# Second attention layer: the reciprocal of the running sums by a guess on VectorE and Newton steps on GpSimd

## The diff under test

The reciprocal on VectorE is replaced. VectorE makes a first guess of 1/csum by integer arithmetic on the bits of csum, directly after the pc multiply of the pair before. GpSimd then does three Newton steps, c = c * (2 - csum * c), each as three tensor-tensor operations of 128 x 512, with a wait on a semaphore between them. They are placed in GpSimd's pair loop ahead of `gain_power` of the same index.

```diff
+    RECIPROCAL_BITS = 0x7EF311C3
...
+        newton = view(T)
+        twos = view(T)
...
@@ GpSimd
+            nc.gpsimd.memset(twos, 2.0).then_inc(twos_set, 1)
+
+            def invert_sum(it):
+                pool.wait_ge(cinv_guessed, it + 1)
+                pool.wait_ge(twos_set, 1)
+                for n in range(3):
+                    if n:
+                        pool.wait_ge(newton_ready, it * 8 + 3 * n)
+                    nc.gpsimd.tensor_tensor(newton, csum, cinv, ALU.mult).then_inc(newton_ready, 1)
+                    pool.wait_ge(newton_ready, it * 8 + 3 * n + 1)
+                    nc.gpsimd.tensor_tensor(newton, twos, newton, ALU.subtract).then_inc(newton_ready, 1)
+                    pool.wait_ge(newton_ready, it * 8 + 3 * n + 2)
+                    nc.gpsimd.tensor_tensor(cinv, cinv, newton, ALU.mult).then_inc(cinv_ready if n == 2 else newton_ready, 1)
+
...
                 with pool.Fori(0, PAIRS) as p:
+                    invert_sum(b * PAIRS + p)
                     gain_power(b * PAIRS + p)
@@ VectorE
-            def inverse_sum(it):
+            def guess_inverse(it):
                 dve.wait_ge(csum_ready, 2 * it + 2)
                 dve.wait_ge(pc_ready, primed(it))
-                nc.vector.reciprocal(cinv, csum).then_inc(cinv_ready, 1)
+                nc.vector.tensor_scalar(cinv.bitcast(i32), csum.bitcast(i32), -1, RECIPROCAL_BITS, ALU.mult,
+                                        ALU.add).then_inc(cinv_guessed, 1)
...
                 dve.wait_ge(pv_turned, it + 1)
                 nc.vector.tensor_tensor(pc, ps[:, 4, :], cinv, ALU.mult).then_inc(pc_ready, 1)
+                if nxt:
+                    guess_inverse(it + 1)
                 dve.wait_ge(pv_ready, it + 1)
...
                     nc.vector.tensor_tensor(am[:, h], ps[:, 2 + h, :].rearrange("p (a t) -> p a t", t=TOK), mask_head,
                                             ALU.mult).then_inc(b_masked, 1)
-                if nxt:
-                    inverse_sum(it + 1)
...
-            inverse_sum(0)
+            guess_inverse(0)
```

More of the change, by code:

```diff
@@ L190, in build_program @@
             q_done k_done s_done vg_done q_ready k_ready s_clipped e_ready vg_read gate_ready
-            a_done a_masked k_turned e_turned ktok_ready etok_ready csum_ready cinv_ready
+            a_done a_masked k_turned e_turned ktok_ready etok_ready csum_ready cinv_ready cinv_guessed newton_ready twos_set
             dv_done statek_ready statev_ready ok_done okn_ready ok_turned top_ready shifted_ready
@@ L208, in build_program @@
          s_done, vg_done, q_ready, k_ready, s_clipped, e_ready, vg_read, gate_ready, a_done, a_masked,
-         k_turned, e_turned, ktok_ready, etok_ready, csum_ready, cinv_ready, dv_done, statek_ready,
+         k_turned, e_turned, ktok_ready, etok_ready, csum_ready, cinv_ready, cinv_guessed, newton_ready, twos_set, dv_done, statek_ready,
          statev_ready, ok_done, okn_ready, ok_turned, top_ready, shifted_ready, pv_ready, total_ready,
```

## What the kernel has to compute

```python
s = clip(x @ Ws, -32, 32)                    # T x 64 per head
z = cumlogsumexp(s, axis=T)
g = exp(concat(z[:1], z[:-1]) - z)           # decay of the state
p = exp(s - z)                               # weight of the new token
hk = hk * g_t + k_t (x) p_t;  ok_t = q_t . hk
pv = softmax(ok, axis=slots)
hv = hv * g_t + p_t (x) v_t;  ov_t = pv_t . hv
o = ov * rsqrt(mean(ov**2) + 1e-5) * g_norm * silu(x @ Wg)
y = o @ Wo
```

## Baseline

| quantity | value |
|---|---|
| median of 3 runs | 1285.06 us (1281.7 to 1285.12) |
| the profiled execution | 1285.31 us, span 1283.3 us |
| TensorE matmul (PE) busy | 1139.2 us, 89% |
| VectorE (DVE) busy | 907.3 us, 71% |
| ScalarE (ACT) busy | 524.9 us, 41% |
| GpSimd (POOL) busy | 88.2 us, 7% |
| RECIPROCAL, line 891, 32 times | 107.0 us, 3343 ns each |
| mean granted TensorE clock | 0.958 |

### Its profile

How to read it: one execution, slowest core, us unless ns; L and a number is a source line. 1 busy time by engine, 2 the same in 40 slices (tenths; PEclk the granted TensorE clock), 3 DMA queues, 4 the chain that set the end, 5 groups by cost and what they waited for, 6 DMA issues and landing times.

```text
span 1283.3 us, 23397 instructions
## 1 busy us (share of the span) xinstructions
PE 1139.2 (89%) x8763; PEld 703.6 (55%) x8776; DVE 907.3 (71%) x1729; ACT 524.9 (41%) x1305; POOL 88.2 (7%) x61
## 2 busy tenths in 40 slices
PE   5767988965799999899999999999999997989997
PEld 3522233332366665766665766665856665836664
DVE  3875577777588888478888478888478887275554
ACT  3686887844233333133334133334124332123332
POOL 1100000000301010001010001010000100000000
PEclk9889999977799999999999999999999998889999
DMA  1411002010200000000000000000000003000000
GB/s 65 186 34 62 30 1 74 2 58 0 83 1 1 0 0 18 2 1 1 0 0 17 2 1 1 0 0 1 1 2 1 0 0 119 1 17 1 33 33 33
DMA packets 7406, 28.24 MB, mean 22 GB/s; under 512 B 1584, under 2 KB 2096, under 8 KB 6448
## 3 DMA queue, kind: packets, MB, share of 16 engines
q1 hardware_dynamic: 7344, 27.35, 5.8%
HBM read 21.05 MB, written 2.10 MB: 18 GB/s over the span
## 4 chain that ended last, share of the span: by engine, by line
issue 78%; DVE 9%; PE 8%; ACT 2%; DMA 1%; POOL 1%; POOLq 0%; DVEq 0%; ACTq 0%; SPq 0%
PE ps L1155 2%; PE ps L1212 2%; PE ps L1145 1%; PE ps L1179 1%; DVE region_b_sb L728 1%; ACT region_b_sb L432 1%; PE ps L1195 1%; DMA region_b_sb<-in_w_ff 1%; DVE region_a_sb L753 1%; DMA region_b_sb<-in_w_out 1%; DVE region_b_sb L746 1%; DVE x_sb L256 1%; DVE bn_sb L240 1%; PE ps L1163 0%; DVE region_b_sb L748 0%
## 5 line engine op out<-in xcount | busy, mean ns | idle before, releaser
L1330 PE MATMUL ps<-region_a_sb 128*128 (+1 forms) x768 | 184.3, 384 | 3.2 <-DVE region_b_sb L864 3.2
L1315 PE MATMUL ps<-region_a_sb 128*128 128x512 f16 x576 | 137.4, 385 | 9.9 <-DVE region_a_sb L850 5.2
L432 ACT ACTIVATE region_b_sb<-ps 128x1024 f32<-128x1024 f32 x128 | 123.3, 1026 | 26.4 <-PE ps L1145 26.3
L1330 PEld LDWEIGHTS ps<-region_a_sb 128*128 128x128 f16 x768 | 73.3, 99 | 80.3 <-issue 9.2
L545 ACT ACTIVATE region_a_sb<-ps 128x128 f32<-128x128 f32 x256 | 66.6, 292 | 109.6 <-PE ps L1451 109.6
L521 ACT CAST region_b_sb<-ps 128x1024 f32 (+1 forms) x32 | 32.4, 1012 | 192.4 <-PE ps L1343 192.4
L904 DVE SCALAR_TENSOR_TENSOR region_a_sb<-ps,region_b_sb 128x128 f32<-128x128 f32 x256 | 69.1, 343 | 56.0 <-POOL region_b_sb L373 56.0
L891 DVE RECIPROCAL region_b_sb<-region_b_sb 128x512 f32<-128x512 f32 x32 | 107.0, 3343 | 0.0
L511 ACT ACTIVATE region_b_sb<-ps 128x256 f32<-128x256 f32 x128 | 49.1, 383 | 139.4 <-PE ps L1330 136.5
L373 POOL TENSOR_TENSOR region_b_sb<-region_b_sb,half_sb 128x8 f32<-128x8 f32 x32 | 52.4, 1636 | 630.4 <-DVE region_b_sb L896 630.4
L1315 PEld LDWEIGHTS ps<-region_a_sb 128*128 (+1 forms) x576 | 53.8, 99 | 68.4 <-issue 12.1
(11 more groups left out here) (168 smaller groups left out, 1992.5 us busy)
## 6 DMA issues: line engine op xcount, KB each, us to landing
w_out_sb<-in_w_all SPq DMA_DIRECT2D x16, 448.0 KB, 4.0
xs_sb<-x_sb SPq DMA_DIRECT2D x8, 512.0 KB, 3.1
region_b_sb<-in_w_ff SPq DMA_DIRECT2D x3, 1024.0 KB, 4.7
region_b_sb<-in_x_t SPq DMA_DIRECT2D x4, 512.0 KB, 3.4
x_sb<-in_x SPq DMA_DIRECT2D x1, 2048.0 KB, 7.8
region_b_sb<-in_w_out SPq DMA_DIRECT2D x1, 2048.0 KB, 8.5
region_a_sb<-in_w_ug SPq DMA_DIRECT2D x1, 2048.0 KB, 8.8
out_x<-x_sb SPq DMA_DIRECT2D x4, 512.0 KB, 2.6
```

The lines of the kernel that those rows point to most:

```text
L432: nc.scalar.activation(probs[:, s % 4], ps[:, 2 * (s % 2):2 * (s % 2) + 2, :], ACT.Exp).then_inc(exp_done, 1)
L1315: last = nc.tensor.matmul(ps[:, bank, :], columns_of(w, k, p, n * 128, 128), xp[:, k, :], start=(i == 0), stop=(i == len(products) - 1))
L1330: last = nc.tensor.matmul(ps[:, c % 2, :], xp[:, k, c * TOK:(c + 1) * TOK], columns_of(w, k, p, QKS, VG), start=(i == 0), stop=(i == len(p ...
```

## Measured

Run time went up by 19.6%.

| | before | changed |
|---|---|---|
| median | 1284.64 us (4 runs, 1281.7 to 1285.12) | 1535.57 us (4 runs, 1531.7 to 1537.21) |
| ratio, 95% interval | | 1.1955 (1.1924 to 1.1985) |
| profiled execution | 1285.31 us, span 1283.3 us | 1531.7 us, span 1529.7 us |
| VectorE busy | 907.3 us | 831.3 us |
| GpSimd busy | 88.2 us | 452.8 us |

The kernel is 251 us slower; 1440 us was forecast, 155 us more than before. First the page of the changed kernel: the busy time of each engine, the shares of the chain of waits, and groups of instructions (busy us, mean ns of one, idle time of the engine before them and what ended it).

A forecast was written before the change was run, and what follows sets the result against it. It took nearly full TensorE as the bound, held up by a new wait for GpSimd: 32 x 4.7 = 150 us, plus 5 to 10 us for a lower clock or slower GpSimd operations, gave 1440 us, range 1390 to 1505 us.

The forecast's parts named there:

- The sign: Whole kernel: slower at a chance of 0.95, faster 0.03, within 0.3% 0.02.
- Where the steps stand: GpSimd queue: Newton steps of pair n+1 follow pair n's power; 4.5 to 4.9 us TensorE idle per pair, first slightly less.
- What the reciprocal was worth: VectorE, second attention layer: of 3.34 us taken off, about 0.5 us lay on the path to power and gated normalisation.
- The size of a Newton operation: GpSimd, 512 columns: 0.99 us plus 0.2 us for start and semaphore, 1.2 us each, 10.8 us for nine.
- The clock: TensorE behind the gaps: lower clock, sharing 5 to 10 us in all with slower GpSimd operations.
- slower GpSimd operations: GpSimd beside VectorE: slower operations, sharing 5 to 10 us in all with a lower TensorE clock.
- The sum: Second attention layer: 32 x 4.7 = 150 us, with 5 to 10 us for clock or slower GpSimd: 1440 us.

## Review

### Why the prediction came out 96 us short

The forecast was 1440 us, in a range up to 1505 us; the change measured 1535.57 us against 1284.64 us before. The sign was right, and the wait came where it was forecast; but the lowered clock was put at a fraction of what it cost, and the Newton operations were sized too small.

**Main cause.** GpSimd takes its instructions in program order, and the nine Newton operations of a pair stand behind the power of the pair before, which waits for a variance that VectorE computes only inside the pair that needs the inverse. So each pair runs variance, power, 12.04 us of Newton operations, and then VectorE's multiply by cinv, the inverse of the running sums. TensorE waits 6.28 us for it in 28 of 32 pairs, and 14.9 us in the first of all: 190.7 us. The matmuls right behind each wait ran at a lowered clock, which added 58.7 us of matmul time. With the same nine operations placed six ahead of the power and three behind it, wait and slow matmuls were gone from every pair but the first, and the kernel took 1316.5 us, so the order accounts for 219 of the 251 us.

**Where the steps stand (right, but for the very first pair).** The prediction said that the power comes first, that the difference becomes idle time of TensorE in each pair, and that the first pair of a batch loses less. The first pairs of the three later batches have no such wait: there the nine steps start behind the layer norm's power, at 606.65 us in one of them, and end 1.6 us before the multiply. The first pair of all lost more and not less, with 14.9 us, as its steps stood behind GpSimd's work on the output weights.

**What the reciprocal was worth (right).** Of the 3.34 us of the reciprocal, 0.5 us a pair was forecast as gain. With the guess alone and no Newton steps a pair took 20.56 us, before 20.94, and the kernel 1271.24 us against 1282.06. For the rest of its 3.34 us the reciprocal had run while TensorE still made the scores that VectorE needed next.

**The size of a Newton operation (too small).** 1.2 us was forecast, from an eighth of a 4096-column operation and a guess of 0.2 us for start and semaphore. They take 1.27 us and follow each other every 1.34 us, so nine take 12.04 us in place of 10.8: 1.24 us a pair, about 35 us in 28 pairs. The two sizes, 7.95 us at 4096 columns and 1.27 us at 512, give 1.86 ns a column and 0.32 us fixed, and 0.08 us lie between operations. The fixed part, nearly 0.4 us and guessed at 0.2, was the error. The Trainium skill, page GPSIMD Engine Reference, section "Performance versus the Vector engine", states about 2.6 cycles an element for a two-input operation at 1.2 GHz, which is an estimate of 1.11 us for 512 columns without dispatch; by that page the nine would have been 10 us plus dispatch, and the measured 12.04 us decides. The slope measured here is 1.86 ns a column, less than the page's figure gives (2.17 ns, an estimate from it).

**The clock (the step that failed).** The prediction put 5 to 10 us in all for "a lower TensorE clock behind the gaps or slower GpSimd operations beside VectorE", without working it out. The clock alone cost 52 to 59 us, by the two measurements that follow. In each wait TensorE executed nothing for 6.28 us; over the 5.45 us behind it the granted clock was 0.60 in one pair and 0.50 in the next, so it stood mostly or wholly at its lower level of 1.2 GHz, and twelve matmuls took 4.0 to 5.2 us in place of 2.75. TensorE's busy time rose by 58.7 us for the same work. With 25 useless matmuls put into 27 of the 29 waits, and VectorE waiting for GpSimd as long as before, the span fell from 1529.7 to 1478.0 us, and the twelve took 2.75 us again. The Trainium skill, page TensorE: Matmul & The Clock Gate, section "What's actually happening", has the array's clock gated by how busy TensorE has lately been; the trace agrees, with the clock lowered behind the idle 6.28 us and full again where matmuls filled them. The cost lies on the path: with the wait filled a pair took 26.78 us in place of 28.95.

**The sum again, with what was measured.** A pair of the changed kernel takes 28.95 us on average (28.5 and 29.4 in turn), 8.0 more than 20.94: 6.28 us of wait, 2.2 us of clock (28.95 less 26.78, the pair with the wait filled), less 0.4 us for the reciprocal. The forecast had 4.7 us.

**What was not foreseen.** The prediction had named slower GpSimd operations; they took 1.26 to 1.28 us with or without VectorE beside them, and it was VectorE that slowed. At three batch boundaries the Newton operations run beside four VectorE operations of the layer norm that read and write SBUF. Together they take 5.38 us, before 1.38, and TensorE waits some 12 us more over the kernel. The 12 that ran beside Newton operations took 1.40 us on average, the 12 like them in other places 0.41 us. VectorE's operations that read PSUM kept their times (0.68 us for a 512-column scaling beside Newton operations and without). The Trainium skill, page SBUF — State Buffer, section "Who interferes with whom", says that a VectorE operation with two inputs in SBUF contends with a GpSimd operation that reads SBUF, and that one in a two-port mode, which a tensor_scalar can enter, holds or waits for the shared ports for a whole instruction. The first agrees with the two 8-column operations of the kernel with the split order, 0.69 and 0.53 us in place of 0.16. The layer norm's four are tensor_scalar operations, and whether they ran in a two-port mode no run shows; that their delay is the ports was not tried by itself.

### What to carry to other kernels

Before moving work to an idle engine, look at what its queue is waiting for when the work becomes ready: here GpSimd was idle 93% of the time, yet at the moment that counted its next instruction was a power whose input came about 7 us after the guess was ready. Of the 12.04 us that stood behind this wait, 6.28 us became idle time of TensorE; split around it, the same work cost 3% instead of 20%. And price a wait of TensorE with the slow matmuls behind it, which cost about a third of the wait again here.

### What the runs showed of the hardware

- Idle time of TensorE as short as 2.26 us was followed by matmuls at the lowered clock in 18 of 22 pairs of the kernel with two Newton steps, and by none in the other 4; the granted clock over the next 5.45 us was 0.69 or 1.00, and the same gap cost 1.5 us or nothing. At 6.28 us it happened in every pair, at 1.7 and 2.7 us in turn.
- A two-input float32 operation of GpSimd over 512 columns took 1.26 to 1.29 us, whether VectorE was busy beside it or not, and one followed the other every 1.34 us with a semaphore between them. It is VectorE that was slowed: an operation over 8 columns with two inputs in SBUF took up to 0.84 us in place of 0.15, while a reduction with one input in SBUF kept its 0.68 us.
- The integer guess on VectorE, 512 columns from SBUF to SBUF, took 0.43 us, where a 512-column copy from PSUM takes 0.68 us and the reciprocal 3.34 us.
